# Attention: the by-key products of a batch taken one step behind the copy of its maxima instead of two

**Profiler page.** The page is one execution under the profiler, slowest core; times in us unless marked ns, Lnnn a source line. Parts: engine busy times, 40 slices in busy tenths (PEclk is TensorE's granted clock), DMA queues, the critical chain, the costliest instruction groups (busy, mean ns, idle before and its releaser), DMA issues. The chain is left out here.

```text
span 794.1 us, 15798 instructions
## 1 busy us (share of the span) xinstructions
PE 575.7 (72%) x5646; PEld 371.1 (47%) x5646; DVE 450.1 (57%) x1192; ACT 410.5 (52%) x877; POOL 244.1 (31%) x491
## 2 busy tenths in 40 slices
PE   0455788998989296927742258988887928999995
PEld 0313445554545193415530136777776823444443
DVE  2663456655544536408946267776775563675653
ACT  0521355665558281427752025656655822677776
POOL 3031111110100434745748343332220033445421
PEclk9755699999999656968965579999999977999996
DMA  9213544322210000151222544443342000000001
GB/s 274 54 32 43 97 95 72 41 35 28 25 28 3 0 1 27 54 141 32 60 71 41 75 61 54 59 62 57 47 55 29 4 0 1 1 14 27 14 14 40
DMA packets 46765, 37.15 MB, mean 47 GB/s; under 512 B 5985, under 2 KB 44129, under 8 KB 46689
## 3 DMA queue, kind: packets, MB, share of 16 engines
q1 hardware_dynamic: 40432, 30.15, 21.6%
q0 software_dynamic: 2048, 4.20, 2.2%
q10 hardware_dynamic: 4208, 1.79, 1.0%
HBM read 13.32 MB, written 9.44 MB: 29 GB/s over the span
## 5 line engine op out<-in xcount | busy, mean ns | idle before, releaser
L671 DVE TENSOR_REDUCE a_nmax<-bank 128x4 f32<-128x384 f32 (+1 forms) x256 | 152.7, 618 | 128.2 <-PE bank L789 77.5
L568 ACT ACTIVATE a_prob<-bank 128x512 f32<-128x512 f32 x256 | 148.2, 599 | 101.4 <-PE bank L809 51.8
L1603 PE MATMUL bank<-c_taps,c_xp 128*128 128x512 f32 x192 | 92.2, 617 | 5.5 <-ACT c_xp L1581 5.5
L831 PE MATMUL bank<-a_prob,a_vs 128*32 128x128 f32 (+1 forms) x1536 | 73.8, 327 | 1.7 <-issue 1.1
L354 POOL TENSOR_TENSOR a_mean<-a_bn 128x4 f32<-128x4 f32 x16 | 5.2, 328 | 211.7 <-DVE a_bn L340 211.5
L792 PE MATMUL bank<-a_ks,qs 127*128 127x128 f16 x512 | 45.6, 227 | 23.2 <-issue 12.6
L789 PE MATMUL bank<-a_ks,qs 127*64 127x96 f16 x1024 | 38.5, 222 | 22.7 <-issue 16.2
L1603 PEld LDWEIGHTS bank<-c_taps,c_xp 128*128 128x128 f32 x192 | 35.3, 195 | 41.5 <-issue 33.8
L831 PEld LDWEIGHTS bank<-a_prob,a_vs 128*32 128x32 f32 x1536 | 41.2, 113 | 27.3 <-issue 18.5
L1512 DVE SCALAR_TENSOR_TENSOR c_hid<-c_th,bank 128x512 f32<-128x512 f32 x32 | 22.0, 687 | 51.9 <-ACT c_th L1588 51.8
L792 PEld LDWEIGHTS bank<-a_ks,qs 127*128 127x128 f16 x512 | 33.1, 101 | 32.4 <-DVE a_nmax L671 17.6
(11 more groups left out here) (241 smaller groups left out, 1245.2 us busy)
## 6 DMA issues: line engine op xcount, KB each, us to landing
qs<-a_hi SPq DMA_DIRECT2D x32, 128.0 KB
qs<-a_lo SPq DMA_DIRECT2D x32, 128.0 KB
h_sorted<-a_empty SPq DMA_DIRECT2D x5, 512.0 KB, 9.6
e_h_in<-h_sorted SPq DMA_DIRECT2D x10, 256.0 KB, 5.4
y_sorted<-e_y SPq DMA_DIRECT2D x10, 256.0 KB, 2.3
x_res<-in_x SPq DMA_DIRECT2D x8, 256.0 KB, 6.8
a_ctx_tok<-in_ctx SPq DMA_DIRECT2D x8, 256.0 KB, 9.2
a_ks<-a_hi SPq DMA_DIRECT2D x16, 128.0 KB
```

What stands on the lines that cost most here:

```text
L568: return f.activation(out, in_, func, **more)
L671: v.tensor_reduce(nmax[t % 2][:, 4 * u:4 * u + 4], src, AX.X, ALU.max, negate=True).then_inc(maxed, 1)
L831: last = mm.matmul(weighted_out[VM * u:VM * u + VM, S * i:S * i + WIDE], values[:, pv % GB, h if layer == 1 else c, :], probs[:, h:h + WID ...
L1603: mm.matmul(tile, xp[g % 2][:, t % GB, k:k + S], taps[:, k, :], start=k == 0, stop=False)
```

**Old kernel.**

- median of 3 runs: 793.96 us (791.8 to 795.28)
- the profiled execution's own time: 795.83 us
- its span: 794.1 us
- PE busy: 575.7 us (72%)
- DVE busy: 450.1 us (57%)
- ACT busy: 410.5 us (52%)
- DMA, mean: 47 GB/s
- maxima copied (`a_nmax_t`), first and last start: 77.5 us and 629.0 us

**Computes.**

```python
# layer 0: 16 query heads of 8 features, ONE key/value head, keys within 32 tokens of the query
scores = jnp.einsum('bhnqd,bnkd->bhnqk', qb, kwin)
scores = jnp.where(valid[None, None], scores, neg)
probs = jax.nn.softmax(scores, axis=-1)
out = jnp.einsum('bhnqk,bnkd->bhnqd', probs, vwin)
...
# layer 1: 16 heads of 8 features, every key
scores = jnp.einsum('bhqd,bhkd->bhqk', q, k) / jnp.sqrt(jnp.float32(D_K))
attn = jax.nn.softmax(scores, axis=-1)
ctx = jnp.einsum('bhqk,bhkd->bhqd', attn, v)
...
x = x + _L0_xattn_ref(_layernorm(x, axis=-1), ctx_1024, ...)
x = x + _L0_ffn_ref(_layernorm(x, axis=-1), ...)
x = x + _L1_xattn_ref(_layernorm(x, axis=-1), ctx_1024, ctx_1024, ...)
x = x + _L1_ffn_ref(_layernorm(x, axis=-1), ...)
```

**Modification.** Five constants in `attention` go down by one each: the by-key products of a batch run 9 steps behind its first one instead of 10, the weighting of the values 10 instead of 11, and the turn of the output, its projection and the addition 11, 12 and 13 instead of 12, 13 and 14. `STEPS` is `B + ADD`, so each attention has 45 steps instead of 46. The copy of the maxima stays at 8. No instruction is added or taken away.

```diff
 def attention(nc, m, a, k, layer):
 
-    QUERY, MAX_TURN, MAX_COPY, KEY, WEIGH, OUT_TURN, OUT_PROJ, ADD = 6, 7, 8, 10, 11, 12, 13, 14
+    QUERY, MAX_TURN, MAX_COPY, KEY, WEIGH, OUT_TURN, OUT_PROJ, ADD = 6, 7, 8, 9, 10, 11, 12, 13
     C_TURN, K_PROJ, X_TURN, Q_PROJ, V_PROJ = 0, 1 - layer, 1, 2, 6
     STEPS = B + ADD
     FILL = range(8, 8 + 2 * (NQ // 2), 2)
```

**After the run.** New time over old: 1.0194, so slower.

The kernel after took 808.56 us (median of 4 runs, 805.77 to 813.87) against 794.06 us before (4 runs, 791.8 to 795.28): a ratio of 1.0194, 95% interval 1.0134 to 1.0254. It is slower by 14.5 us. The profiled execution of after has a span of 808.4 us, that of before 794.1 us.

The account below looks back on a forecast made before the run. TensorE, working in order, was taken to set the pace. 793.96 + 14.5 (layer 1 stalls) + 2 (layer 0 stalls) - 5.9 (drain steps) = 804.5, put at 803 us for waits elsewhere, between 789 and 813.

Parts of the forecast that it names:

- TensorE paces both attentions and the change only shortens the time between the maxima's transfer and its use: Steady part of both attentions: TensorE sets the pace in order; no work removed, maxima needed in the very next step.
- In layer 1 a transfer issued behind the key transfers takes 8 us, with 5.1 us of time: Layer 1: maxima issued at 496.66 land 8.0 us later, at 504.7; TensorE needs them at 501.78, 5.1 us after issue.
- Five stalls of 2.9 us, 14.5 us: Layer 1: TensorE stands still 2.9 us in each of five groups whose key transfers fall in the full pipeline, 14.5 us.
- The other transfers take 1.8 us and cost nothing: Maxima transfers with the usual landing, 1.8 us (called the median of all 64), have time enough and add nothing.
- Layer 0: two stalls of 1 us, less a drain step of 3 us, so about 1 us gained: Layer 0: perhaps two stalls of some 1 us beside query transfers and a buffer filling; one drain step saved.
- The two drain steps give back 2 x 2.96 us: End of each attention: one drain step of 2.96 us saved, as measured in layer 1; twice that is 5.9 us.
- The early by-key products, which were to hide in the fill: Fill of the attentions: the by-key products that now come early should hide in its idle time; no size given.
- Waits elsewhere take up part of the stalls, so 803 and not 804.5 us: Whole kernel: waits elsewhere may take up part of a stall, lowering the forecast from 804.5 to 803 us.
- The way to the other side that was named: TensorE's existing waits for layer norm and maxima absorb the stalls, leaving two drain steps, 788 us; faster by over 0.5%: 0.17.

**Why the prediction was right, and what it mis-sized.**

The main cause of the 14.5 us: the 4 KB transfers of the maxima land 6 to 9 us after their issue where larger transfers are under way, TensorE now needs them in the very next step, and it stands still for 14.1 us in all; behind the two longest of these stalls it also ran at a lower clock. With that dependence alone taken away the kernel took 788.29 us instead of 808.56 us.

- *TensorE paces both attentions and the change only shortens the time between the maxima's transfer and its use.* Right: work and order kept, dependence removed, the loss was gone (788.29 us).
- *In layer 1 a transfer issued behind the key transfers takes 8 us, with 5.1 us of time.* Right in kind and place: with the key transfers cut to a sixteenth, those transfers landed in 1.7 to 3.0 us instead of 6.0 to 8.0 us, and TensorE's waits for them in layer 1 fell from 10.3 to 1.2 us.
- *Five stalls of 2.9 us, 14.5 us.* Mis-sized, with two errors that nearly cancel, so that the near sum is in part luck. The stalls behind key transfers were six, of 0.66, 1.12, 2.78, 0.18, 1.69 and 2.56 us, 9.0 us; the landings took 6.0 to 8.0 us and the time ahead of the need was 5.3 to 6.7 us, so 2.9 us was near the longest and not the usual one. Three small ones elsewhere bring the waits in layer 1 to 10.3 us. From its first to its last turn of the maxima layer 1 lost 16.2 us, 5.9 us more than it waited, and nothing in the sum stood for that. Of these some 1.4 us came in the fill. A part of the rest is the clock: behind the stall of 2.78 us it was 0.63 over 4 us instead of 1.00, and three runs of matmuls took 1.62 us longer. Over the whole stretch it was 0.93 of 185.3 us instead of 0.96 of 169.1 us. But in the kernel without the dependence it was 0.94 of 171.1 us, so not all of the lower clock comes from the stalls: set against that kernel the stretch was 14.2 us longer, 10.3 us of it waits, and the clock accounts for some 3 us by these shares (0.07 x 185.3 less 0.06 x 171.1 = 2.7), an estimate.
- *The other transfers take 1.8 us and cost nothing.* Wrong as read. The 1.8 us was called the median of all 64, but the trace of before gives a landing only for every second one, 32 of them; the other half, which holds the latest of layer 0, had none. In the trace of after all 64 have one and the median is 2.6 us.
- *Layer 0: two stalls of 1 us, less a drain step of 3 us, so about 1 us gained.* This step failed. Four waits were measured, 1.33, 1.86, 0.32 and 0.29 us, 3.8 us in all, layer 0 had lost 6.7 us by its last turn of the maxima, and it ended 3.9 us later, not 1 us sooner. The transfers that stall there were issued 4.3 to 4.5 us behind the start of the query transfers, with a load of the context and, for the two longest, the zero fill of the buffer beside them; they took 8.8, 9.2, 7.8 and 7.7 us. Which of the three kinds of traffic holds them up was not tried. The two long stalls are those with the fill.
- *The two drain steps give back 2 x 2.96 us.* Right: 2.8 and 2.95 us in the traces, and 6.0 us in the kernel whose by-key products no longer depend on the maxima. The early by-key products, which were to hide in the fill, did so in layer 0; in layer 1 some 1.4 us were lost there.
- *Waits elsewhere take up part of the stalls, so 803 and not 804.5 us.* They did so a little: in layer 1 the waits of TensorE ahead of its by-query products whose end the profile doesn't name fell from 12.6 to 10.0 us. What the sum left out outweighed it: 808.56 us.

The way to the other side that was named, stalls absorbed and 788 us, is the time that the kernel without the dependence took; the absorption itself did not happen.

**What to carry to other kernels.**

The distance in a software pipeline between a small transfer and its use must be set by the latest landing in the busy stretches and not by the usual one; a trace in which nobody waits for the transfer shows that landing, if one looks at each place of the group by itself and counts how many transfers have a landing recorded at all. A stall of TensorE can cost more than its length: behind those of 2.78 and 2.56 us the clock was lower, behind those of 1.69 and 1.12 us it was not. Before one stage is moved alone, look at which double buffer ties it to the next: here two steps instead of one between the exponentials and their use, with two buffers, made the kernel take 878.0 us instead of 808.6 us.

**What the runs showed of the hardware.**

- A 4 KB transfer on ScalarE's own queue, whose queue was otherwise empty, landed in 1.7 us in quiet stretches and in 8.0 us when four transfers of 128 KB had begun on SyncE's queue 2.8 us ahead of it; it landed as the traffic ended (DMA share 0.60, 0.69, 0.59, 0.30, then 0.03). A queue of its own did not take it past the others.
- The packets of that transfer show where the time went. It has 16 rows of 256 B, each with a packet of 4 B right behind it, 32 packets on queue q10. Half of them ran from 526.15 to 526.72 and none in the 3.8 us that followed. The other half ran from 530.56 to 531.14, after the last packet of SyncE's queue q1 had ended at 530.49. The two lines are the windows 525.5 to 527 and 530 to 532.5 us:

```profile
q10 hardware_dynamic: 16, 0.00, 0.9%
...
q10 hardware_dynamic: 16, 0.00, 1.8%
```

- All 20 landings above 4.5 us in the kernel after have this split, eight rows on time and eight behind a gap of 1.1 to 4.6 us. Why half of the rows wait and the other half do not, no run here separates. From the last packet to the landing there were 1.3 us, against 0.3 us for the transfer issued at 631.43.
- The Trainium skill, "DMA: Bandwidth & Descriptors", section "Queues, rings and completion order", says that the DMA engines take turns between their queues, and that the increment of the semaphore "lands only after every earlier write from that SDMA engine, across its queues". Eight of the rows agree with taking turns; the other eight got no turn until the larger traffic had ended. The second statement can bear on the 1.3 us at the end alone, as the late rows themselves had not run before.
- All 13 landings of 2.5 to 4 us in the kernel after have another form, fifteen rows on time and one late. In 12 of them a 16 KB packet of an instruction queue (q8) had begun ahead of the late row, 0.4 to 1.6 us after the issue. One of them is in the drain of layer 1, where the DMA share was near nothing: issued at 639.47, it took 3.6 us and cost a stall of 0.62 us. Its first 30 packets ran by 640.81, the instruction packet from 641.05 to 641.98, and the last two packets from 641.96. The same step with the key transfers cut shows the same, with 3.65 us.
